# A graph-attention layer: who stores the turned tokens, where the sums are stored, and where one bias addition stands

## The diff under test

SyncE stores a tile's sum and issues the next pair's loads for the same half right behind it, then stores the normalized tokens of the pair. The stores of the turned tokens are issued by ScalarE, behind its two copies of the same pair. On VectorE the norm of the next pair is moved between the two bias additions of a pair.

```diff
--- before.py
+++ after.py
@@ -774,38 +774,26 @@
             phase_end(sp, 3)
 
 
-            def load(g, first=False):
-                for s in range(2):
-                    t = 2 * g + s
-                    if not first:
-                        hold("P4", "sum_ok", t - 1)
-                    sp.dma_start(nbuf(s, 0, D), t_xs[tile_rows(t), :]).then_inc(ld[s], 16)
-                    sp.dma_start(nbuf(s, 256, D), t_y[tile_rows(t), :]).then_inc(ld[s], 16)
-
-            def store_tokens(g):
+            def load(g, s):
+                t = 2 * g + s
+                sp.dma_start(nbuf(s, 0, D), t_xs[tile_rows(t), :]).then_inc(ld[s], 16)
+                sp.dma_start(nbuf(s, 256, D), t_y[tile_rows(t), :]).then_inc(ld[s], 16)
+
+            def pass_tokens(g, last=False):
                 for s in range(2):
                     t = 2 * g + s
                     hold("P4", "sum_ok", t + 1)
                     sp.dma_start(t_x2[tile_rows(t), :], nbuf(s, 512, D)).then_inc(sta[s], 16)
+                    if not last:
+                        load(g + 1, s)
+                for s in range(2):
+                    t = 2 * g + s
                     hold("P4", "xn_ok", t + 1)
                     sp.dma_start(t_xn2[tile_rows(t), :], nbuf(s, 768, D)).then_inc(stb[s], 16)
 
-            def store_turned(g):
-                for s in range(2):
-                    t = 2 * g + s
-                    hold("P4", "xT_sb", t + 1)
-                    sp.dma_start(t_xn2T[tile_rows(t), :], nbuf(s, 1024, D)).then_inc(std[s], 16)
-
-            load(0, True)
-            load(1)
-            store_tokens(0)
-            with sp.Fori(1, NG - 1) as g:
-                load(g + 1)
-                store_tokens(g)
-                store_turned(g - 1)
-            store_tokens(NG - 1)
-            store_turned(NG - 2)
-            store_turned(NG - 1)
+            load(0, 0)
+            load(0, 1)
+            ahead_groups(sp, NG, pass_tokens)
             for s in range(2):
                 stored(sp, "P4", "a", s, NG)
                 stored(sp, "P4", "b", s, NG)
@@ -1875,6 +1863,11 @@
                     need(act, "P4", "mm_a", t - 1)
                     stored(act, "P4", "d", s, g)
                     cp(nbuf(s, 1024, D), psT[s][:, 0:D]).then_inc(sg["xT_sb"], 1)
+                for s in range(2):
+                    t = 2 * g + s
+                    need(act, "P4", "xT_sb", t + 1)
+                    act.nop(nofuse=True)
+                    act.dma_start(t_xn2T[tile_rows(t), :], nbuf(s, 1024, D)).then_inc(std[s], 16)
             plain_groups(act, NG, body)
             phase_end(act, 4)
 
@@ -2494,15 +2487,16 @@
                              ALU.mult, ALU.mult))
 
             def body(g, last_pair=False):
-                if not last_pair:
-                    front(g + 1)
-                for s in range(2):
-                    t = 2 * g + s
-                    need(v, "P4", "mm_a", t + 1)
+                def scores(s):
+                    need(v, "P4", "mm_a", 2 * g + s + 1)
                     qk_stored(v, s, g)
                     tt(nbuf(s, 1280, D1), psA[s][:, 0:D1], qk_bias[:, :], ALU.add).then_inc(sg["ev_a"], 1)
                 if not last_pair:
+                    front(g + 1)
+                scores(0)
+                if not last_pair:
                     tokens(g + 1)
+                scores(1)
             front(0)
             tokens(0)
             ch.groups(NG - 1, body)
```

## What the kernel has to compute

```python
def _L0_ffn_ref(x, attention_mask, wr, br, w1, b1, w2, b2):
    weights = (jnp.einsum('bsd,do->bso', x, wr) + br)[..., 0]
    _, idx = jax.lax.top_k(weights, k)
    sel_idx = idx[:, :kk]                      # half of the tokens are chosen
    ...
    y = y * w_sel[..., None]
    processed = jnp.zeros_like(x).at[batch_idx, sel_idx].set(y)
    return processed + x

x = x + _L0_ffn_ref(_layernorm(x, axis=-1)[None], ...)[0]
xn = _layernorm(x, axis=-1)
# second layer, graph attention on xn
q = linear(x, wq, bq)
k = linear(x, wk, bk)
scores = jnp.sum(q[dst] * k[src], axis=-1) * scale
```

## Where the time went without the edit

| what | value |
| --- | --- |
| median of 3 runs | 6760.32 us (6754.8 to 6762.92) |
| the profiled execution's own time | 6759.98 us |
| its span | 6757.3 us |
| busy over the span: PE, DVE, ACT, POOL | 79%, 47%, 40%, 54% |
| the stage that changes, copies of turned tokens | from 2863.5 to 3087.2 us |
| granted TensorE clock, 2900 to 3090 us | 0.58 |

### Its profile

The page is one execution under the profiler, slowest core; times in us unless marked ns, Lnnn a source line. Parts: engine busy times, 40 slices in busy tenths (PEclk is TensorE's granted clock), DMA queues, the critical chain, the costliest instruction groups (busy, mean ns, idle before and its releaser), DMA issues. The chain is left out here.

```text
span 6757.3 us, 108892 instructions
## 1 busy us (share of the span) xinstructions
PE 5323.5 (79%) x22641; PEld 4070.1 (60%) x22641; DVE 3188.9 (47%) x10797; ACT 2693.6 (40%) x7088; POOL 3672.7 (54%) x4192
## 2 busy tenths in 40 slices
PE   3476767656666669756999999998986699999999
PEld 2244444434444458634777777666665588888888
DVE  8822222211111134545777777666665344444443
ACT  3333333332223222102555555555554244444443
POOL 2377777777777723235777777777774111111110
PEclk6588888888888879858999999999998899999999
DMA  6444444455555533254555555555554211111110
GB/s 141 142 124 125 125 125 124 125 134 138 137 138 137 135 91 106 84 170 139 148 148 147 146 146 146 139 138 139 139 139 84 90 31 30 30 29 30 30 30 6
DMA packets 489465, 744.78 MB, mean 110 GB/s; under 512 B 117334, under 2 KB 372046, under 8 KB 488105
## 3 DMA queue, kind: packets, MB, share of 16 engines
q0 software_dynamic: 171232, 467.42, 25.8%
q1 hardware_dynamic: 317770, 273.29, 16.5%
HBM read 593.23 MB, written 147.19 MB: 110 GB/s over the span
## 5 line engine op out<-in xcount | busy, mean ns | idle before, releaser
L1220 PE MATMUL psB<-reg 128*128 128x257 f32 x4896 | 1544.6, 409 | 363.0 <-DMA reg<-t_hs,sidx 305.2
L1029 POOL DMA_INDIRECT reg<-t_xn,sidx x1632 | 1547.3, 948 | 515.2 <-issue 469.7
L1029 POOL DMA_INDIRECT reg<-t_hs,sidx x1632 | 1550.6, 950 | 502.9 <-issue 477.9
L1220 PEld LDWEIGHTS psB<-reg 128*128 128x128 f32 x4896 | 893.6, 199 | 658.3 <-issue 315.9
L1479 PE MATMUL psA<-reg,fold 128*128 128x257 f32 x3264 | 1008.5, 390 | 137.5 <-DVE nb L2534 129.0
L2201 DVE TENSOR_TENSOR reg<-psT,slot_c 128x1024 f32<-128x1024 f32 x204 | 249.8, 1225 | 1584.4 <-PE psB L1220 1584.0
L2534 DVE SCALAR_TENSOR_TENSOR nb<-psA,reg 128x257 f32<-128x257 f32 x1632 | 665.6, 421 | 498.1 <-DMA reg<-t_xn,sidx 274.8
L1933 ACT COPY reg<-psB 128x257 f32<-128x257 f32 x1630 | 605.6, 372 | 737.3 <-PE psB L1220 714.6
L1220 PE MATMUL psA<-reg 128*128 128x257 f32 x1632 | 556.9, 458 | 401.4 <-DMA reg<-t_hs,sidx 385.2
L1479 PEld LDWEIGHTS psA<-reg,fold 128*128 128x128 f32 x3264 | 592.9, 190 | 327.4 <-DVE nb L2534 224.2
L990 POOL TENSOR_TENSOR nb<-nb,half 128x1 f32<-128x1 f32 x300 | 163.9, 564 | 1061.8 <-DVE nb L2066 1040.6
(11 more groups left out here) (440 smaller groups left out, 6689.2 us busy)
## 6 DMA issues: line engine op xcount, KB each, us to landing
t_sum<-reg SPq DMA_DIRECT2D x408, 128.5 KB
reg<-t_qk SPq DMA_DIRECT2D x1632, 16.1 KB
reg<-t_hs,sidx POOLq DMA_INDIRECT x1632
reg<-t_xn,sidx POOLq DMA_INDIRECT x1632
nb<-in_x SPq DMA_DIRECT2D x100, 128.0 KB, 2.2
nb<-t_xnT SPq DMA_DIRECT2D x100, 128.0 KB
nb<-t_xn2T SPq DMA_DIRECT2D x100, 128.0 KB, 3.7
t_sum<-zrow SPq DMA_DIRECT2D x5, 1285.0 KB
```

Source lines behind the costliest of these rows:

```text
L1029: nc.gpsimd.indirect_dma_start(out=GR[:, slot, 0:D], out_offset=None, in_=table_[:, :], in_offset=bass.IndirectOffsetOnAxis(ap=sidx[:, h, ...
L1220: return mm(psums[:, 0:D1], SEL[:, s, :], GR[:, ring_slot, :], start=True, stop=True)
```

## Timing with the edit

The edit saved 1.1% of the run time.

| | kernel before | changed kernel |
| --- | --- | --- |
| median | 6761.62 us (6754.8 to 6764.36, 4 runs) | 6685.27 us (6678.57 to 6691.66, 4 runs) |
| ratio | 1 | 0.9888, 95% interval 0.9875 to 0.9901 |
| span of the profiled execution | 6757.3 us | 6676.8 us |
| first to last copy of turned tokens | 223.7 us | 142.2 us |
| the same for one of 24 pairs | 9.3 us | 5.9 us |

I call the time from the first to the last copy of turned tokens the stage's length. The time fell by 76 us. Between the two profiled executions the spans differ by 80.5 us and the stage by 81.5 us: the whole gain lies in this stage. The stage's length is read from one execution of each kernel, and how much it varies between executions of the same kernel is not shown.

The account below looks back on a forecast made before the run. It took a ring through SyncE's queue to set 9.3 us a pair; cut, POOL's 5.6 us plus later transfers gave 6.3. Saving 3.0 us over 24 pairs, about 71 us, gave 6760.3 - 71 = 6689 us, range 6668 to 6722.

Parts of the forecast that it names:

- The ring that set 9.3 us a pair: SyncE's queue: norm, this pair's stores, previous pair's turned stores, landing, copy, matmuls, both bias additions, next norm; 9.3 us.
- The turned store leaves right behind its copy, a pair earlier: Choice-and-norm loop: the wait of about 4 us between norm and copy shrinks to the turning alone.
- The norm no longer stands behind the second tile's matmuls.: VectorE's order in the choice-and-norm loop: the next turning follows those matmuls at once; no separate size.
- The order of sums and loads: SyncE's queue: loads now stand behind the stores of the sums, named beside transfers landing later; no separate size.
- The rings that are left: Choice-and-norm loop after the cut: POOL about 5.6 us, VectorE about 5.1 us; pair put at 6.3 us.
- the row of work of POOL: POOL in the loop: two roots 1.09 us plus two scatters at 2.24 us each, about 5.6 us a pair.
- transfers that land later: DMA in the loop: with the engines busier, transfers land later; the pair is put at 6.3 us, not 5.6.
- the crowding: DMA transfers in the loop: later landings lift the pair from POOL's 5.6 us to 6.3 us.
- The forecast of 0.84 for the DMA share: DMA engines in the loop: busy 4.7 us a pair, which at 5.6 us a pair would be 0.84.
- VectorE's 5.1 us: VectorE's ring in the loop: sums, statistics, root, norm and addition, estimated at about 5.1 us a pair.
- The sum: Whole kernel: 3.0 us less a pair over 24 pairs, about 71 us, so 6760.3 - 71 = 6689 us.
- The other side: Loop: crowded loads and stores land 3 us later, pair stays 9.3 us or above, about 6765 us; slower 0.02.

## Looking back

### Why the prediction was right

In what follows the stage is the loop of choice and norm, and its length is the time from the first to the last copy of turned tokens in one profiled execution. A ring is a closed row of waits that releases the next pair of tiles, and so sets the time of a pair.

**The main cause.** The ring that set 9.3 us a pair ran through the place of one store in SyncE's order. SyncE issued the turned tokens' store of a pair last, behind a wait for the next pair's norm; the copy of that next pair needed the buffer that this store was to empty, and the norm after it needed the matmuls behind the copy. The shown number: with nothing changed but this store's place within SyncE's own order, the stage fell from 223.7 to 169.0 us, two thirds of the 81.5 us that the whole change brought, and the kernel took 6711.4 us against 6766.5. TensorE's wait for the copies went from 88.0 to 10.1 us, and that of VectorE's additions for the matmuls from 83.1 to 0.3. The prediction named this ring.

**"The turned store leaves right behind its copy, a pair earlier", so that the copy no longer waits for it.** Right. With that part alone, on ScalarE's queue, the stage took 164.5 us, 59.2 us less, and the kernel 6704.2 us against 6766.5. Beside the store moved within SyncE's order, the other queue adds at most 4.5 us of the stage (169.0 against 164.5), and part of that may be that the store no longer stands behind four loads. The Trainium skill, "DMA: Bandwidth & Descriptors", section "Issuing engines are not separate DMA queues", says that starting DMAs from several engines saves only the time that the issuing engine's sequencer takes to start them. This case agrees: the two issues take 0.99 us of SyncE's queue a pair (24 us in 24 pairs), and of the 59.2 us about 54.7 came with the place in the order alone.

**"The norm no longer stands behind the second tile's matmuls."** Right, and its worth hangs on what else is there. With this part alone the stage lost 39.1 us, since it shortens the same ring, and the kernel took 6731.1 us against 6766.5; on top of the other two parts it is worth 10.3 us of the stage (the changed kernel with the norm put back took 6694.2 us, 8.9 us more). The prediction gave no price for it by itself.

**The order of sums and loads.** The prediction saw only a risk in it, the loads standing behind the stores of the sums. It brought 12.0 us of the stage (164.5 to 152.5, both with the turned stores on ScalarE's queue and without the norm's move). With the turned stores alone moved, VectorE waited 21.7 of 100 us for stores of sums to land, because the second tile's store stood behind a wait for the norm (SyncE still waited 41.1 us for norms in that stage, and 3.5 in the changed kernel). Here the prediction had the sign wrong. What this part brings once the norm is moved was not measured.

**The rings that are left.** The prediction put the row of work of POOL (two roots, two index copies, two scatters) at 5.6 us a pair, VectorE's at 5.1, and raised the pair to 6.3 us for transfers that land later. Measured: 5.9 us. The mis-sized term is the crowding: 0.7 us allowed, about 0.3 us measured. With the two stores of normalized and turned tokens cut from 128 to 16 rows, the DMA share fell from 0.88 to 0.67 and the pair to 5.64 us, the row of POOL, in one execution. The forecast of 0.84 for the DMA share was near: 0.86 in the stage of the changed kernel. That transfers land later was right too (the turned store 3.1 us instead of 2.0, the scatter 3.7 instead of 3.0), but of that no more than about 0.3 us a pair was on the path. The prediction names no rows for VectorE's 5.1 us. In one pair of the changed kernel it is 6.1 us from a sum to the next pair's, 1.3 of them waits for a load and a scatter to land, so about 4.8 us without them.

**The sum.** 3.0 us a pair over 24 pairs was put at 71 us (it is 72) and gave 6689 us; measured were 76 us and 6685.27 us. In the traces it was 3.4 us a pair and 81.5 us. So the sum was short by about 10 us of the stage, and that the medians come nearer to it can be spread: the four runs of the changed kernel lie between 6678.6 and 6691.7 us.

**The clock.** The matmuls of the query-key product became faster, from a mean of 646 to 544 ns, which could be taken for a cause of its own. It is not what the main part rests on: with the store moved within SyncE's order alone they still took 624 ns, 22 ns less for each of the 8 in a pair, at most 4 us of the 54.7. In the changed kernel no addition of VectorE waited for a matmul.

**The other side.** A ring through the crowded loads that would hold the pair at 9.3 us did not form: in the changed kernel VectorE waited 13.2 us in the whole stage for loads.

The gains of the two parts alone, the turned stores on ScalarE's queue (59.2 us) and the norm between the additions (39.1 us), come to 98 us before the third is counted, and the whole brought 81.5: both cut the same ring, and behind it stands the next one at 5.6 us. A second buffer in front of the scatter, whose landing VectorE's additions waited for 16.0 us of the changed kernel's stage, was not tried.

### What to carry to other kernels

An issuing queue is a program with waits in it, and a store placed last in it inherits every wait ahead of it. Where an engine sits idle until "DMA out<-buffer", look not only at how long the transfer takes (2.0 us here) but at when it was issued, and at which wait the queue stood before it (SyncE waited 71.6 us for norms here). Moving the issue ahead of that wait, in the same queue or another, took TensorE's wait for the copies from 88.0 to 10.1 and 5.9 us. Do not price it by the idle time of the engine that waits: ScalarE's idle time ended by the store was 206.8 us, and the stage fell by 54.7 to 59.2. Price parts that cut one ring together and not one by one, and stop the sum at the next ring.

### What the runs showed of the hardware that I had not expected

The mean granted clock over the stage was 0.58 in the kernel before (9.3 us a pair) and higher in every shorter stage, but it does not follow the length of the pair alone: 0.68 with only the norm moved (7.7 us a pair), 0.66 with the turned stores earlier in SyncE's order (7.0 us), 0.74 with the turned stores alone on ScalarE's queue (6.9 us) and 0.74 in the changed kernel (5.9 us). The mean matmul of the query-key product took 646, 620, 624, 553 and 544 ns in the same order. In the kernel before these matmuls lay on the ring (VectorE's additions waited 83.1 us for them); in the changed kernel no addition waited for one. Why the clock differs between two stages of 7.0 and 6.9 us a pair is not shown.
